# Row numbers made in the tokens' bank behind each block's entry, and earlier splits of the second layer's first weight loads

### What does this kernel compute?

```python
def _L0_ffn_ref(x, w_fc, w_proj, w_gate):
    router_probs = jax.nn.softmax(router_logits, axis=-1)
    top_p, top_i = jax.lax.top_k(router_probs, K)            # K = 2 of NE = 8
    top_p = top_p / jnp.sum(top_p, axis=-1, keepdims=True)
    h_all = jnp.einsum('btc,che->bthe', x, wf)               # c = 192, h = 768
    h = jnp.take_along_axis(h_all, top_i[:, :, None, :], axis=-1)
    h = jax.nn.gelu(h, approximate=True)
    o_all = jnp.einsum('bthk,hce->btcke', h, wp)
    o = jnp.take_along_axis(o_all, top_i[:, :, None, :, None], axis=-1)[..., 0]
    return jnp.einsum('btck,btk->btc', o, top_p)

def _L1_ffn_ref(x, router_w, w1, w2):
    topk_w, topk_idx = jax.lax.top_k(probs, TOP_K)           # TOP_K = 8 of 16
    ...
    for e in range(NUM_EXPERTS):
        h = jax.nn.gelu(xt @ w1[:, off:off + wd])
        out = out + comb[:, e:e + 1] * (h @ w2[off:off + wd, :])

h = h + _L0_attn_ref(_layernorm(h), ...)
h = h + _L0_ffn_ref(_layernorm(h), ...)
h = h + _L1_attn_ref(_layernorm(h), ...)                     # fake-quantised, integer softmax
h = h + _L1_ffn_ref(_layernorm(h), ...)
```

### What does the change do?

Row numbers of the first four places go to four different banks (4, 5, 7 and 3), those of the other twelve to columns 256 and up of bank 6, where the tokens are transposed. `numbered(b + 4)` is issued behind `entry(b + 1)` instead of ahead of it; `project` no longer waits for each place's numbers, but `turned` does. On VectorE `row_numbers` follows `block_lo`, `choose_rest` moves from the start to behind block 5, and the split of expert 4's first piece moves into block 0, so that the list of later splits is shifted by one piece there and on ScalarE. Loads 0 and 1 of the second mixture are split by ScalarE ahead of the attention's last transposes and by VectorE in two places ahead of the mixture; GpSimd splits none. Four numbers of fills change (20 to 40, 30 to 36, 60 to 42, and 6 new ones ahead of the first entry).

```diff
--- before.py
+++ after.py
@@ -511,6 +511,12 @@
 
 
         NUMBERED = [2, 3, 0, 1] + list(range(4, BLOCKS))
+        NUMBER_BANKS = [(4, 0), (5, 0), (7, 0), (3, 0)] + [(6, 256)] * (BLOCKS - 4)
+
+        def numbers_of(place):
+
+            bank, at = NUMBER_BANKS[place]
+            return PB[bank][:, at:at + 8]
 
         K_HEADS_ACT = (4, 5)
 
@@ -661,15 +667,6 @@
                                    ALU.mult, ALU.add).then_inc(pow2_ready, 1)
             pool.wait_ge(v1_mm, 6)
             pool.memset(comb_t[:], 0.0).then_inc(pool_filled, 1)
-            for piece in range(3):
-                pool.wait_ge(w_hi_done[0], piece + 1)
-                if piece < 2:
-                    pool.tensor_tensor(fc_lo[:, 0, piece], fc_raw[:, 0, piece], fc_hi[:, 0, piece].bitcast(F32),
-                                       ALU.subtract).then_inc(w_lo_done[0], 1)
-                else:
-                    for part, cols in ((pj_head, slice(0, 128)), (pj_tail, slice(128, D))):
-                        pool.tensor_tensor(part[1][:, 0], pj_raw[:, 0, :, cols], part[0][:, 0].bitcast(F32),
-                                           ALU.subtract).then_inc(w_lo_done[0], 1)
 
 
         @block.tensor
@@ -761,7 +758,7 @@
                     last = pe.matmul(PB[7][:, d * E0:NT * E0], ones, flat[:, 0:(NT - d) * E0], start=False,
                                      stop=d == NT - 1, skip_group_check=True)
                 last.then_inc(rank_mm, 1)
-                fill(30, 3)
+                fill(36, 3)
 
                 def gathered(b):
 
@@ -778,6 +775,10 @@
 
                     pe.wait_ge(blk_in[b % 3], 16 * (b // 3 if b % 3 < 2 else b // 3 + 1))
                     pe.wait_ge(blk_lo_ready, 2 * b)
+                    if b >= 3:
+                        pe.wait_ge(rows_ready, min(b + 2, BLOCKS))
+                    if b + 1 >= SENT:
+                        pe.wait_ge(slot_w_ready, min(b + 2, BLOCKS) - SENT)
                     for kc in range(KC):
                         last = pe.transpose(PB[6][:, kc * 128:(kc + 1) * 128], blk_x[:, b % 3, kc * 128:(kc + 1) * 128], ident[:])
                     last.then_inc(blk_mm, 1)
@@ -785,18 +786,21 @@
                 def numbered(place):
 
                     n = NUMBERED[place]
+                    out = numbers_of(place)
                     pe.wait_ge(pick_ready, place + 1)
-                    if place:
+                    if place > 4:
                         pe.wait_ge(rows_ready, place)
-                    if place >= 5:
-                        pe.wait_ge(blk_y_ready, place - 4)
+                    if place > SENT:
+                        pe.wait_ge(slot_w_ready, place - SENT)
+                    if place >= 4:
+                        pe.wait_ge(blk_lo_ready, 2 * (place - 2))
                     for i in range(NT):
-                        last = pe.matmul(PB[7][:, 256:259], pick[:, place % 2, i, :], v_cols[:, n, i, 0:3],
+                        last = pe.matmul(out[:, 0:3], pick[:, place % 2, i, :], v_cols[:, n, i, 0:3],
                                          start=i == 0, stop=i == NT - 1)
                     if n >= SENT:
                         pe.wait_ge(tables_ready, 3)
                         for i in range(NT):
-                            last = pe.matmul(PB[7][:, 260:263], pick[:, place % 2, i, :], w_cols[:, n - SENT, i, 0:3],
+                            last = pe.matmul(out[:, 4:7], pick[:, place % 2, i, :], w_cols[:, n - SENT, i, 0:3],
                                              start=i == 0, stop=i == NT - 1)
                     last.then_inc(rows_mm, 1)
 
@@ -820,6 +824,8 @@
                         pe.wait_ge(ex_lo[piece], min(b, E0 - 1) + 1)
                     if b >= 2:
                         pe.wait_ge(blk_gelu, 2 * b - 2)
+                    if b == 1:
+                        pe.wait_ge(rows_ready, 4)
                     for n in range(2):
                         cols = slice(384 * n, 384 * (n + 1))
                         out = PB[2 * (b % 2) + n][:, 0:384]
@@ -836,6 +842,8 @@
                         pe.wait_ge(blk_gelu, 2 * b + n + 1)
                         if b:
                             pe.wait_ge(hid_t_lo_ready, 2 * b - 1 + n)
+                        else:
+                            pe.wait_ge(rows_ready, n + 1)
                         for j in range(3):
                             last = pe.transpose(PB[4 + n][:, j * 128:(j + 1) * 128],
                                                 blk_hid[:, (3 * n + j) * 128:(3 * n + j + 1) * 128], ident[:])
@@ -849,9 +857,8 @@
                         pe.wait_ge(blk_y_ready, min(b, SENT))
                     if b > SENT:
                         pe.wait_ge(y_last_lo_ready, b - SENT)
-                    pe.wait_ge(rows_ready, min(b + 5, BLOCKS))
-                    if b + 5 > SENT:
-                        pe.wait_ge(slot_w_ready, min(b + 5, BLOCKS) - SENT)
+                    if b == 0:
+                        pe.wait_ge(rows_ready, 3)
                     for j in range(T0):
                         if j % 3 == 0:
                             pe.wait_ge(hid_t_lo_ready, 2 * b + j // 3 + 1)
@@ -876,17 +883,18 @@
                 gathered(0)
                 pe.wait_ge(tables_ready, 1)
                 numbered(0)
+                numbered(1)
+                fill(6, 2)
                 entry(0)
-                numbered(1)
                 gathered(1)
                 numbered(2)
                 numbered(3)
                 for b in range(BLOCKS):
                     turned_hidden(b)
+                    if b + 1 < BLOCKS:
+                        entry(b + 1)
                     if b + 4 < BLOCKS:
                         numbered(b + 4)
-                    if b + 1 < BLOCKS:
-                        entry(b + 1)
                     if b + 2 < BLOCKS:
                         turned(b + 2)
                     if b > SENT:
@@ -1024,7 +1032,7 @@
                 if i % 2 or i == 4:
                     last.then_inc(y0_mm, 1)
             turn_weights(1)
-            fill(20, 1)
+            fill(40, 1)
             pe.wait_ge(wint_t_ready, 6)
             transpose_x(1)
             fill(4)
@@ -1143,7 +1151,7 @@
 
             pe.wait_ge(v1_ready, 10)
             pe.wait_ge(quot_ready, 1)
-            fill(60, 6)
+            fill(42, 6)
             turn_rows(0)
             fill(3, 6)
             pe.wait_ge(cls_ready, 1)
@@ -1308,15 +1316,16 @@
                 act.wait_ge(ex_lo[2], AHEAD)
                 hidden(0)
                 block_hi(1)
-                late = [(e, piece) for e in range(AHEAD + 1, E0) for piece in range(3)]
+                late = [(e, piece) for e in range(AHEAD, E0) for piece in range(3)]
                 for b in range(BLOCKS):
                     hidden_hi(b)
                     if b + 1 < BLOCKS:
                         hidden(b + 1)
                     if b + 2 < BLOCKS:
                         block_hi(b + 2)
-                    for e, piece in late[2 * b - 2:2 * b] if b else ():
-                        expert_hi(e, piece)
+                    for e, piece in late[2 * b:2 * b + 2]:
+                        if e > AHEAD:
+                            expert_hi(e, piece)
                     block_out(b)
 
             def ffn():
@@ -1341,8 +1350,8 @@
                 def next_weights(x):
 
                     j, load = TILES[x].j, TILES[x].load
-                    if j <= 2 and load + 1 < LOADS:
-                        if j == 2 and load > 0:
+                    if j <= 2 and 0 < load < LOADS - 1:
+                        if j == 2:
                             act.wait_ge(pj_mm, 4 * load)
                         weights_hi(load + 1, j)
 
@@ -1520,6 +1529,9 @@
             turned_rows(2, 1)
             turned_rows(3, 0)
             turned_rows(3, 1)
+            for load in range(2):
+                for piece in range(3):
+                    weights_hi(load, piece)
             for g in range(2):
                 act.wait_ge(o1t_mm, g + 1)
                 src = PB[1 + g][:, :].bitcast(BF16)[0:DC, 0:512].rearrange("p (i j q) -> p i j q", i=2, j=2)
@@ -1530,8 +1542,6 @@
                         last.then_inc(act_done, 1)
                 act.wait_ge(act_done, 4 + g)
                 last.then_inc(o1t_ready, 1)
-            for piece in range(3):
-                weights_hi(0, piece)
             layernorm(3)
             softmax_exp(1, E1)
             ffn()
@@ -1760,13 +1770,16 @@
                 def row_numbers(place):
 
                     n = NUMBERED[place]
+                    numbers = numbers_of(place)
                     dve.wait_ge(rows_mm, place + 1)
-                    dve.tensor_scalar(rows_at[:, n, :], PB[7][:, 257:259], PB[7][:, 256:257], NO_ROW, ALU.add,
+                    if place >= 4:
+                        dve.wait_ge(blk_hi_ready, place - 1)
+                    dve.tensor_scalar(rows_at[:, n, :], numbers[:, 1:3], numbers[:, 0:1], NO_ROW, ALU.add,
```

(22 more changed lines are left out.)

### Where does the old version spend its time?

One profiled execution on the slowest core, in us unless ns is written; L12 is line 12 of the kernel. 1 busy time (PEld: TensorE's weight loads), 2 busy tenths in 40 slices (PEclk: granted clock), 3 DMA queues, 4 the chain that ended last, 5 costly groups with the idle time before them and its releaser, 6 DMA issues.

```text
span 343.6 us, 5998 instructions
## 1 busy us (share of the span) xinstructions
PE 275.2 (80%) x2135; PEld 240.7 (70%) x2135; DVE 238.5 (69%) x666; ACT 175.5 (51%) x386; POOL 60.6 (18%) x82
## 2 busy tenths in 40 slices
PE   5999979778999898999782071999329889999991
PEld 5877863568989888899672050776218579999980
DVE  1069796875797555434868998977588679888851
ACT  1028656133677444353273985382302787777740
POOL 4140000031534424321200009400050000000000
PEclk9999995698999999999998555799558999999997
DMA  7991685020764000003600000000020035443402
GB/s 199 286 335 46 191 290 179 2 65 28 214 190 135 25 16 3 4 3 93 217 0 2 0 0 0 3 0 2 1 107 2 1 97 170 163 156 84 95 3 48
DMA packets 12846, 29.67 MB, mean 86 GB/s; under 512 B 2380, under 2 KB 4685, under 8 KB 12800
## 3 DMA queue, kind: packets, MB, share of 16 engines
q1 hardware_dynamic: 10816, 26.47, 24.9%
q0 software_dynamic: 2000, 2.81, 3.1%
HBM read 28.52 MB, written 3.32 MB: 93 GB/s over the span
## 4 chain that ended last, share of the span: by engine, by line
PE 58%; DVE 25%; ACT 5%; issue 4%; DMA 4%; SPq 1%; DVEq 0%; ACTq 0%
PE bank L728 9%; PE bank L698 9%; PE bank L708 6%; PE bank L933 3%; DMA embed_in<-embed_in_dram 3%; PE bank L858 3%; PE bank L860 2%; PE bank L859 2%; PE bank L827 2%; PE bank L840 2%; PE bank L916 2%; PE bank L918 2%; DVE experts L1748 2%; PE bank L831 2%; PE bank L829 2%
## 5 line engine op out<-in xcount | busy, mean ns | idle before, releaser
L698 PE MATMUL bank<-zeros 128*128 128x260 bf16 x293 | 41.3, 307 | 6.8 <-ACT quot L1478 6.8
L698 PEld LDWEIGHTS bank<-zeros 128*128 128x128 bf16 x293 | 31.1, 109 | 15.3 <-issue 8.4
L858 PE MATMUL bank<-experts,hid_t_hi 128*128 128x192 f32 (+1 forms) x96 | 27.2, 284 | 0.4 <-DVE rows_at L1764 0.3
L860 PE MATMUL bank<-experts,hid_t_lo 128*128 128x192 f32 (+1 forms) x96 | 26.4, 275 | 0.0
L1282 ACT ACTIVATE blk_hid<-bank 128x384 f32<-128x384 f32 x32 | 15.6, 492 | 20.9 <-PE bank L831 20.9
L859 PE MATMUL bank<-experts,hid_t_hi 128*128 128x192 f32 (+1 forms) x96 | 26.3, 274 | 0.0
L728 PE MATMUL bank<-hid_hi,pj_parts 128*128 128x260 f32 x96 | 24.9, 281 | 0.0
L1339 ACT ACTIVATE hid_hi<-hid_w 128x260 fp32r<-128x260 f32 x48 | 18.6, 422 | 12.2 <-DVE hid_w L1860 11.8
L1782 DVE TENSOR_TENSOR hid_t_lo<-bank,hid_t_hi 128x384 fp32r<-128x384 f32 x32 | 16.3, 551 | 9.6 <-ACT hid_t_hi L1289 9.6
L621 POOL DMA_INDIRECT y_scratch<-blk_y,rows_at x14 | 15.7, 1122 | 38.6 <-ACT blk_y L1304 38.6
L1757 DVE TENSOR_TENSOR blk_lo<-bank,blk_hi 128x128 fp32r<-128x128 f32 (+1 forms) x32 | 7.7, 281 | 20.7 <-ACT blk_hi L1274 20.7
(11 more groups left out here) (418 smaller groups left out, 841.2 us busy)
## 6 DMA issues: line engine op xcount, KB each, us to landing
ex_raw<-fc_dram SPq DMA_DIRECT2D x16, 384.0 KB, 3.8
ex_raw<-pj_dram SPq DMA_DIRECT2D x8, 576.0 KB, 4.9
fc_raw<-fc_dram SPq DMA_DIRECT2D x6, 512.0 KB, 3.6
embed_in<-embed_in_dram SPq DMA_DIRECT2D x8, 352.0 KB, 8.3
pj_raw<-pj_dram SPq DMA_DIRECT2D x6, 384.0 KB, 4.2
xn<-comb_dram SPq DMA_DIRECT2D x8, 260.0 KB, 3.4
tok_w_b<-comb_dram SPq DMA_DIRECT2D x6, 260.0 KB, 3.7
y_scratch<-no_rows_dram SPq DMA_DIRECT2D x1, 960.0 KB, 5.6
```

What stands on the lines that cost most here:

```text
L698: pe.matmul(PB[bank][:, 0:HALF], zeros[:, 0:128], zeros[:], start=True, stop=True, skip_group_check=True)
L858: pe.matmul(PB[7][:, 0:D], hid_t_hi[:, j, :], p0_hi[:, e, j, :], start=j == 0, stop=False)
L860: last = pe.matmul(PB[7][:, 0:D], hid_t_lo[:, j, :], p0_hi[:, e, j, :], start=False, stop=j == T0 - 1)
```

### How long did it take before?

| what | value |
|---|---|
| time, median of 3 runs | 343.17 us (342.64 to 346.08) |
| the profiled execution | 345.53 us, its span 343.6 us |
| PE (TensorE) busy | 275.2 us, 80% |
| DVE (VectorE) busy | 238.5 us, 69% |
| ACT (ScalarE) busy | 175.5 us, 51% |
| POOL (GpSimd) busy | 60.6 us, 18% |
| granted TensorE clock, mean | 0.889 |
| granted clock, 50 to 52 us | 1.00 |
| granted clock, 55 to 60 us | 0.50 |
| granted clock, 81 to 83 us | 0.50 |
| granted clock, 214.7 to 217 us | 0.50 |
| granted clock, 220 to 224 us | 1.00 |

### What was expected?

The prediction took TensorE to bound the blocks and VectorE to become the limit at the first gate. It summed 4.0 + 3.0 - 2.0 + 2.0 + 1.5 + 1.0 = 9.5 us gained, so 333.7 us, between 329.5 and 338.5.

### What happened to the run time?

New time over old: 0.964, so faster.

The changed kernel takes 332.23 us (median of 4 runs) against 344.62 us for the kernel before, timed beside it: 12.4 us less. Some executions of a kernel take several per cent longer than its others at a lower mean granted clock (here one of the four, 337.62 us), and the ratios given, here 0.964 with a 95% interval of 0.955 to 0.972, leave them out. The two profiled executions have spans of 343.6 and 329.7 us, 13.9 us apart, and that difference is what the table splits. Each figure is the start in us of the same instruction in both traces.

A forecast was written before the change was run, and what follows sets the result against it.

The forecast's parts named there:

- Blocks 7 to 11: Five first-mixture blocks that read an expert's number and make row numbers: 0.8 us off each by closing the entry gap, 4.0 us.
- The blocks' start: Start of the first mixture's blocks: the 1.61 us wait on numbers and most of a half-clock stretch go, 3.0 us gained.
- The later splits: Blocks 0 to 5: VectorE almost full, the choosing lands in block 5, expert 5's loads start later; 2.0 us lost.
- The first gate: Ahead of the first gate: twenty more fills close TensorE's 2.44 us idle, transposes and gate run at full clock, 2.0 us gained.
- The softmax: Second attention's softmax: 60 fills end after their successor's data are there; eighteen fewer give back about 1.5 us.
- The second mixture: Second mixture: the 1.28 us gap shrinks because two splits on each engine leave it, 1.0 us gained.
- The strongest way to a slower kernel: Blocks 1 to 6: later loads reach ScalarE too late, 2 us waits in each eat 12 us, giving 345.7 us; slower had chance 0.03.

### Why the prediction held in its sum, and where its steps did not

The forecast was 333.7 us with a range of 329.5 to 338.5; 332.23 us were measured, 12.4 us less than before where 9.5 had been summed up. The number is nearer than the steps: one term came out near its size with half its reason, one partly by chance, one loss was put too high, and one saving was not foreseen. **The main cause is the first mixture's blocks.** Their row numbers (the five or ten short matmuls that find which tokens a later block fetches) no longer stand between the hidden transposes and the next entry, and no longer share a bank with the result of the second matmul. From the first entry to block 12 the blocks gave 8.1 us of the 13.9 us between the two traces. With the numbers put back ahead of the entry, the banks kept apart, about 5.7 us were lost again; the order alone, in the kernel before, gained 3.4 us (342.17 against 345.57 us), most of it in block 0. Blocks 7 to 10, at full clock in all traces, took 23.09 us together before, 22.17 with the order alone, 20.53 with the banks apart and the old order, and 19.32 with both.

- **Blocks 7 to 11, 4.0 us forecast.** It measured 4.7 us: blocks of 5.7 to 5.9 us became 4.8 to 4.9. The read does make the gap: with an expert fixed in the code, the entries of blocks 2 to 7 had none behind the same kind of numbers, and the entry of block 8 had 0.94 us. The step was incomplete in its reason. It put all on the read of the expert's number behind short work. In the trace before, the numbers' matmuls also waited for ScalarE's copy out of the bank that they shared (the copy ended at 140.28 us, they began at 140.42), which held the sequencer until the transposes were nearly done, and only then came the read, with 0.78 us of gap. With banks apart and the old order the gap was 0.16 us and three of the blocks took 5.2 to 5.3 us, but in one the numbers waited 0.69 us for VectorE and the clock fell, 8.2 us. That trace is of an execution of 349.8 us; whether the faster ones, of 337.3 and 338.9 us, have this fall is open. With the new order and the shared bank the gap was gone, but the second matmul (`project`) waited 0.34 to 0.67 us for the numbers and the blocks took 5.3 to 5.9 us. Neither change alone gave all of it, and of the two the banks gave more (2.6 of 3.8 us in blocks 7 to 10, the order 0.9).
- **The blocks' start, 3.0 us forecast.** It measured 3.8 us (5.67 less 1.86). About 2.0 us lie ahead of block 0's transposes, where the wait of 1.61 us went, and 1.85 us in block 0 itself (5.17 us instead of 7.02), where the clock had been at 0.50 from 81 to 83 us and now stayed at 1.00; the order alone gave that second part as well (5.16 us). Putting the rest of the choosing back at the start lengthened nothing there (4.30 against 4.31 us from the first entry to the first transposes), so the wait did not go because the choosing had left. The four banks are the likely cause: numbers in a bank of their own no longer wait for VectorE to read the ones ahead. No run took the banks away at the start, or put back VectorE's other work there, so this is argued and not shown.
- **The later splits, a loss of 2.0 us forecast.** From block 1 to block 7 the net was a loss of 0.4 us. Blocks 1, 2, 4 and 5 each took 4.8 us, faster than before, and two were slower. In block 3 TensorE waited 0.83 us for a fetch of tokens that was started at 84.22 and landed at 92.5, while the expert weights kept the DMA engines at a share of 0.81. In block 6's stretch, of 7.05 us, the choosing stood ahead of VectorE's half of the hidden split, for which TensorE waited 1.36 us; with the choosing at the start it took 5.5 us. In both, TensorE waited 0.43 us for the split of the last expert's weights, whose load ScalarE had waited for, and that is most of the 0.7 us over 4.8. The forecast costs came, about 3.2 us over 4.8 in those two blocks, but the gains of the four blocks around them had been left out, so the term was 1.6 us too large a loss.
- **The first gate, 2.0 us forecast: this step failed.** It said that the idle time of 2.44 us makes the clock fall, and that twenty more fills buy 2.0 us. The two traces do differ by 1.86 us there, and the changed kernel's gate ran at clock 1.00 where the other's was at 0.50. But with the old 20 fills back in the changed kernel, and the same 2.44 us of idle, the clock also stayed at 1.00 and the first entry came 0.35 us sooner. In three traces with 20 fills the gate's eight matmuls took 3.92, 3.36 and 2.20 us. The step took one execution's clock for a sure consequence of the gap, and that it came out near 2.0 us is in part the luck of which executions were traced. The Trainium skill, "TensorE: Matmul & The Clock Gate", Part 1, "What's actually happening", says that the same kernel shows a different number of slow matmuls from run to run. These traces agree: behind the same idle time the eight matmuls took 2.20 to 3.92 us. With 40 fills they took 2.20 us in all five traces, so these fills may make the good case surer. The times do not show it: with all the old fills back the kernel took 332.57 us, against 332.23 us.
- **The softmax, 1.5 us forecast.** The stretch fell from 29.7 to 28.2 us, and with 60 fills back it was 29.3 us: 1.05 us are the fills, the rest varies with the clock. The prediction did not see what 42 fills risk. In two of the four traces with 42 the clock fell to 0.50 behind them and the softmax took 38 us instead of 28. With 60 in one of those kernels it took 28.7 us, and the median went from 340.46 to 333.99 us. Of the sixteen runs of the four kernels with 42 fills, eight took 339 us or more (four of them 349 us or more); of the eight runs of changed kernels with 60 fills, none took over 336.9 us. Only two of the eight that took 339 us or more were traced, so the softmax is known to be the cause in these two alone, and in the one of 349.8 us it makes up only 10 of the 18 us.
- **The second mixture, 1.0 us forecast.** It measured 1.3 us (12.54 to 13.83 in what was gained), and the gap of 1.28 us is gone.
- **Missed altogether, 1.0 us.** GpSimd no longer splits weights beside VectorE's work on the projection. With the split of the second mixture's first load put back on GpSimd, the addition of the bias took 0.91 us instead of 0.56 and the stretch from the attention's output to the projection's extremes grew by 1.04 us. The Trainium skill, "GPSIMD Engine Reference", section 1, says that GpSimd shares its SBUF interfaces with VectorE and contends with instructions that have two SBUF inputs; the trace agrees, as the addition has two and slowed, and the multiplication, with one input from PSUM, stayed at 0.56 us.

The strongest way to a slower kernel had been waits of ScalarE for late loads, 2 us in each of six blocks. Such waits came, but the longest were 0.87 and 0.83 us.

Three things stay open. How often 42 fills end in the half clock, and what else makes a run take 349 us, is not known. How the 5.7 us lost by the old order are divided in a run of 337 us is not known either. And why the fetch of block 3 took 8 us is argued from the traffic beside it; no run took that traffic away.

### What carries over to other kernels?

A short matmul with a wait of its own can cost more than its busy time. Here ten of them, 0.5 us of work, came with blocks of 5.9 us instead of 4.6, and with a register read behind them that left a gap of 0.6 to 0.9 us. Putting them behind the long group and giving their output a bank that the second matmul does not use brought the block to 4.9 us; either alone left most blocks at 5.2 us or more. Read the granted clock of a stretch in several executions before putting a price on fills, and don't trim a warm-up on the evidence of one trace: here 1 us saved stood against 10 us at risk, and the changed kernel with the old fills was as fast (332.57 against 332.23 us).

### What the chip showed that was not expected

- The clock can fall back soon after a warm-up on hardly any idle time: with 42 fills it was at 0.97 and 1.00 for 6 us, TensorE idle for 0.38 us of them, and then at 0.60 and at 0.50 to the end of the softmax, with TensorE busy all the while. In the changed kernel's own trace it was idle for 1.16 us of the 6 us behind the clock's rise, and the clock stayed at 1.00.
- After the same 2.44 us of idle the clock fell in one trace (gate at 0.50), in part in another, and not at all in a third.
- An indirect fetch kept GpSimd for 3.00 us, where the median of the fourteen was 1.17 us, and its data landed 8.3 us after its start, where the median was 2.9 us.
